# Search begun ahead of the last stores' landing, and ones multiplied around the token list

## The diff under test

The semaphores of the output phase's stores (40 early and 9 late ones of `xn2_rows`, four of `out`) now live over both phases and are cleared at the end of the kernel, with one more barrier. SyncE no longer waits for the stores at the end of the output phase. VectorE waits for the 40 early stores before its search, SyncE for those of `out` before it loads W2, and GpSimd for all before it gathers. The search's tiles are moved to the arena's start, under the blocks stored early. TensorE multiplies ones by ones, 4 times behind each of six sets of seven list matmuls and 30 times behind the last.

```diff
+X2_EARLY = 40
...
-        q_in, n_in, xb_in, base_out = four("o_qin"), four("o_nin"), four("o_xbin"), four("o_baseout")
+        q_in, n_in, xb_in, base_out = four("o_qin"), four("o_nin"), four("o_xbin"), m.base_out
...
-                sp.dma_start(m.xn2_d[b * P:(b + 1) * P, :], X2[:, b, :]).then_inc(x2_out, 16)
+                sp.dma_start(m.xn2_d[b * P:(b + 1) * P, :], X2[:, b, :]).then_inc(m.x2_early if b < X2_EARLY else m.x2_late, 16)
...
-            sp.wait_ge(x2_out, 16 * NB)
-            for u in range(4):
-                sp.wait_ge(base_out[u], 16 * len(range(u, NB, 4)))
...
-    HOT = take(NB * P // 2, BF16).rearrange("p (b q) -> p b q", b=NB)
-    PLACE = take(NB * KT // 2 + 1, BF16)[:, 0:NB * KT].rearrange("p (b t) -> p b t", b=NB)
-    LIST = take(NB * KT, BF16).rearrange("p (b k t) -> p b k t", b=NB, k=2)
-    XG = take(UP * DW).rearrange("p (b c) -> p b c", b=UP)
-    BG, TMP, RES = (take(4 * D).rearrange("p (b c) -> p b c", b=4) for _ in range(3))
...
     WT, TOKEN = take(KT), take(KT, I32)
+    HOT = take(NB * P // 2, BF16).rearrange("p (b q) -> p b q", b=NB)
+    PLACE = take(NB * KT // 2 + 1, BF16)[:, 0:NB * KT].rearrange("p (b t) -> p b t", b=NB)
+    LIST = take(NB * KT, BF16).rearrange("p (b k t) -> p b k t", b=NB, k=2)
+    assert take.at <= X2_EARLY * DW
+    XG = take(UP * DW).rearrange("p (b c) -> p b c", b=UP)
+    BG, TMP, RES = (take(4 * D).rearrange("p (b c) -> p b c", b=4) for _ in range(3))
...
             sp.dma_start(W1, a.L0_ffn_w1.rearrange("(k p) n -> p k n", p=P)).then_inc(w_in, 16)
+            for u in range(4):
+                sp.wait_ge(m.base_out[u], 16 * len(range(u, NB, 4)))
             sp.dma_start(W2, a.L0_ffn_w2.rearrange("(c p) n -> p c n", p=P)).then_inc(w_in, 16)
...
+            pool.wait_ge(m.x2_early, 16 * X2_EARLY)
+            pool.wait_ge(m.x2_late, 16 * (NB - X2_EARLY))
+            for u in range(4):
+                pool.wait_ge(m.base_out[u], 16 * len(range(u, NB, 4)))
             pool.wait_ge(token_made, 1)
...
+            def keep_busy(n, ins, signal):
+                if signal is not None:
+                    ins.then_inc(signal, 1)
+                for _ in range(n):
+                    nc.tensor.matmul(PH[:, 0, 0:P], f.ones, f.ones, start=True, stop=True)
+
             pe.wait_ge(part_listed, 1)
             for b in range(NB):
...
-            ins.then_inc(listed, 1)
+                if b % 7 == 6:
+                    keep_busy(30 if b == NB - 1 else 4, ins, listed if b == NB - 1 else None)
...
             bits = m.weight[:, :].bitcast(I32)
+            dve.wait_ge(m.x2_early, 16 * X2_EARLY)
...
+        lasting = [nc.alloc_semaphore(n) for n in ("x2_early", "x2_late", "base_out0", "base_out1", "base_out2", "base_out3")]
+        m.x2_early, m.x2_late, m.base_out = lasting[0], lasting[1], lasting[2:]
...
+        nc.clear_and_free_semaphores(lasting)
+        nc.all_engine_barrier()
```

More of the change, by code:

```diff
@@ L1452, in output_phase @@
             "o_squared", "o_rooted", "o_inverted", "o_scaled", "o_summed", "o_x1", "o_spread"))
-        x2_made, base_made, weighed, x2_out = (sem(n) for n in ("o_x2", "o_base", "o_weighed", "o_x2out"))
+        x2_made, base_made, weighed = (sem(n) for n in ("o_x2", "o_base", "o_weighed"))
         lined, tabled, begun = sem("o_lined"), sem("o_tabled"), sem("o_begun")
@@ L1688, in feed_forward_phase @@
     WT, TOKEN = take(KT), take(KT, I32)
+    HOT = take(NB * P // 2, BF16).rearrange("p (b q) -> p b q", b=NB)
[4 more added lines that the diff above has]
+    BG, TMP, RES = (take(4 * D).rearrange("p (b c) -> p b c", b=4) for _ in range(3))
+    assert take.at <= 17000
     W1 = spot(2 * FF).rearrange("p (k n) -> p k n", k=2)
```

## What the kernel has to compute

```python
xn = _layernorm(x, axis=-1)
x = x + _L0_gnn_ref(xn, ...) + _L0_mix_ref(xn[None], ...)[0]
x = x + _L0_ffn_ref(_layernorm(x, axis=-1)[None], ...)[0]

# _L0_ffn_ref
weights = (jnp.einsum('bsd,do->bso', x, wr) + br)[..., 0]
k = max(1, int(CAPACITY * s))
kk = k - 1 if k > 1 else 1
_, idx = jax.lax.top_k(weights, k)
sel_idx = idx[:, :kk]
sel = jnp.take_along_axis(x, sel_idx[:, :, None], axis=1)
h = jax.nn.gelu(jnp.einsum('bkd,dh->bkh', sel, w1) + b1)
y = jnp.einsum('bkh,hd->bkd', h, w2) + b2
y = y * w_sel[..., None]
processed = jnp.zeros_like(x).at[batch_idx, sel_idx].set(y)
return processed + x
```

## The kernel as it stood

| what | us |
|---|---|
| median of the timed runs | 1885.6 |
| lowest of the timed runs | 1881.85 |
| span of the profiled execution | 2215.2 |
| last store of the output phase issued at | 1975.4 |
| first instruction of the search at | 1980.5 |
| token list made at | 2015.9 |
| first gathered row tile transposed at | 2019.2 |
| last clear of semaphores starts at | 2214.7 |

### One profiled run, no edit

One profiled execution on the slowest core, in us unless ns is written; L12 is line 12 of the kernel. 1 busy time (PEld: TensorE's weight loads), 2 busy tenths in 40 slices (PEclk: granted clock), 3 DMA queues, 4 the chain that ended last, 5 costly groups with the idle time before them and its releaser, 6 DMA issues. The chain is left out here.

```text
span 2215.2 us, 34794 instructions
## 1 busy us (share of the span) xinstructions
PE 1811.0 (82%) x6863; PEld 1123.4 (51%) x6864; DVE 1382.6 (62%) x2648; ACT 1089.6 (49%) x2759; POOL 993.6 (45%) x1104
## 2 busy tenths in 40 slices
PE   7999954888788887887887887888788889945997
PEld 3444423555454554554554554555454548833665
DVE  5755435666766776676676666667666767973111
ACT  3444422555555554554555555555555558962221
POOL 3111243555555555555555555555555504422442
PEclk9999977888988999988888899889899899977999
DMA  7555673666666666666666566666666607961110
GB/s 243 188 187 193 209 218 111 180 183 181 194 170 188 186 190 188 187 180 182 178 188 189 168 184 192 182 175 193 180 186 190 180 26 198 242 182 36 57 57 28
DMA packets 215275, 374.91 MB, mean 169 GB/s; under 512 B 33761, under 2 KB 139466, under 8 KB 215162
## 3 DMA queue, kind: packets, MB, share of 16 engines
q0 software_dynamic: 70592, 232.25, 36.6%
q1 hardware_dynamic: 140522, 139.01, 21.1%
q10 hardware_dynamic: 4080, 2.76, 0.4%
HBM read 311.06 MB, written 63.65 MB: 169 GB/s over the span
## 5 line engine op out<-in xcount | busy, mean ns | idle before, releaser
L967 POOL DMA_INDIRECT arena<-kv_rows,source x816 | 784.7, 962 | 700.2 <-PE PACC L1116 463.6
L1096 PE MATMUL PQ<-block_rows,arena 128*128 x1664 | 579.2, 442 | 99.2 <-DVE arena L1254 38.2
L1017 ACT ACTIVATE block_rows<-PACC x832 | 319.9, 385 | 668.7 <-PE PACC L1116 246.0
L1110 PE MATMUL PACC<-arena 128*128 (+1 forms) x1664 | 626.0, 461 | 19.1 <-DVE PACC L1328 8.0
L1096 PEld LDWEIGHTS PQ<-block_rows,arena 128*128 128x128 f32 x1664 | 336.1, 217 | 184.9 <-issue 129.2
L1268 DVE TENSOR_TENSOR arena<-arena,PSM 128x1056 f32<-128x1056 f32 x208 | 259.2, 1247 | 112.8 <-remote 79.7
L1116 PEld LDWEIGHTS PACC<-arena 1*128 1x128 bf16 x832 | 76.1, 92 | 480.8 <-issue 480.8
L1110 PEld LDWEIGHTS PACC<-arena 128*128 128x128 f32 x1664 | 280.8, 207 | 62.6 <-issue 44.7
L1254 DVE TENSOR_TENSOR arena<-PQ,arena 128x1024 f32<-128x1024 f32 x208 | 254.1, 1222 | 53.0 <-issue 24.6
L1116 PE MATMUL PACC<-arena 1*128 1x1 bf16 x832 | 144.0, 173 | 167.0 <-ACT block_rows L1017 152.7
L520 PE MATMUL PP<-w_project,arena 128*128 128x512 f32 x588 | 264.9, 600 | 3.6 <-DVE arena L682 3.6
(11 more groups left out here) (267 smaller groups left out, 2050.1 us busy)
## 6 DMA issues: line engine op xcount, KB each, us to landing
arena<-rel_rows SPq DMA_DIRECT2D x104, 256.0 KB
arena<-kv_rows,source POOLq DMA_INDIRECT x832
kv_rows<-arena SPq DMA_DIRECT2D x49, 260.0 KB
w_project<-chunk_tables SPq DMA_DIRECT2D x52, 132.0 KB
xn_rows<-arena SPq DMA_DIRECT2D x49, 128.5 KB
xn_rows<-arena SPq DMA_DIRECT2D x49, 128.0 KB, 1.9
mix_v_rows<-arena SPq DMA_DIRECT2D x49, 128.0 KB
mix_k_rows<-arena SPq DMA_DIRECT2D x49, 128.0 KB
```

Source lines behind the costliest of these rows:

```text
L967: nc.gpsimd.indirect_dma_start(out=RING[:, u * GROUP + j, :], out_offset=None, in_=m.kv_d[:, :], in_offset=bass.IndirectOffsetOnAxis(ap=m. ...
L1017: nc.scalar.activation(m.QA[:, ds(w // 4, AW)], PA[:, ds(bank(w % 4), AW)], ACT.Copy).then_inc(shut, 1)
L1096: ins = nc.tensor.matmul(PQ[:, q % 2, j * D:(j + 1) * D], OHT[:, q // 2, 4 * (q % 2) + j, :], m.QA[:, ds(start, D)], start=True, stop=True)
L1110: nc.tensor.matmul(PA[:, ds(bank(v % 4), AW)], OH[:, q // 2, 4 * (q % 2) + j, :], m.arena[:, ds(place + (4 * q + j) * KVW + D, AW)], start ...
```

## Measured

The kernel needs nearly the same time, 0.18% less.

The change made the kernel slightly faster: medians of 1878.3 us against 1882.07 us, a ratio of 0.9982 with a 95% interval of 0.9974 to 0.9989, which by that ratio is 3.4 us (2.1 to 4.9 us).

What follows compares the result with a forecast made beforehand. The path was taken to run through the store wait, search, token list, first gather and first tile, then long TensorE runs. -3.7 + 0.7 - 1.5 = -4.5 us from some 1884 us gave 1879.5 us, between 1873 and 1887 in 8 of 10.

Steps and rivals of the forecast that it cites:

- the store wait: End of the output phase: SyncE's 3.7 us wait for the last stores of the output, ahead of the search, goes.
- the new waits ahead of the search and of the second weight load: VectorE's wait is for forty stores that left some twenty microseconds earlier; the second weight load has the whole search to land.
- The extra clear and barrier: Kernel's end: one more clear and barrier add about 0.7 us, with SyncE waiting at most 0.6 us in a barrier.
- The ones: TensorE, between the list's sets: four at 0.11 us or so fit beside 0.49 us of matmuls in VectorE's 1.0 us.
- The way to a slower time: List and first tile: ones of 0.21 us outlast the gather, add 5 us, lose the clock's gain; 1886 us, no own chance.
- The clock step: First tile: if thirty ones raise the clock, 32 matmuls take 3.5 or 4 us, not 6.67: 2.5 less, 1.5 counted.
- a stand of 3.8 us of ScalarE: After the first tile: the chain stands 3.8 us on an unknown queue; a fixed end there loses some clock gain.

## Review

### Why the forecast came close, and which of its terms were off

The forecast was a gain of 4.5 us: 3.7 us for the store wait and 1.5 us for the clock, less 0.7 us for one more clear and barrier. The 3.4 us measured (2.1 to 4.9) are near it, and the difference is not clear of noise.

The main cause of the gain is the wait for the output phase's last stores, which left the path. From the issue of the last store to the first instruction of the search the kernel before took 5.19 us and the change 1.44 us, 3.75 us less, and the search with the list stayed at 35.1 us. With the moved waits alone, and no ones multiplied, the kernel took 1877.28 us, a ratio of 0.9981, and the full change 0.9982.

From the last store on, the stretches of the profiles add up as follows (us; the columns are the second profile of the kernel before, the two profiles of the change, and the one with the waits alone):

| stretch | before | change, first | change, second | waits alone |
|---|---|---|---|---|
| last store issued to search | 5.19 | 1.44 | 1.45 | 1.44 |
| search to last list instruction | 35.12 | 35.10 | 35.10 | 35.10 |
| that to the first gather | 0.47 | 1.02 | 1.02 | 1.03 |
| first gather to the first tile's first matmul | 4.24 | 4.03 | 4.03 | 4.36 |
| that to the second group's first matmul | 10.79 | 9.60 | 7.98 | 9.40 |
| that to the end of the last scatter's issue | 172.61 | 172.61 | 172.61 | 172.61 |
| that to the end of the span | 8.51 | 8.97 | 8.90 | 8.95 |
| sum | 236.93 | 232.77 | 231.09 | 232.89 |

Point by point:

- The store wait was counted at 3.7 us and measured 3.75 us. That the new waits ahead of the search and of the second weight load would cost nothing was right: the search and the list took the same time to 0.02 us.
- The six new waits on GpSimd were not weighed, and this term was missing from the sum. They stand ahead of GpSimd's wait for the token list. They were met some 30 us early, and yet the first gather starts 1.02 us after VectorE's last list instruction starts, in place of 0.47 us. With those waits put on VectorE the gather was back at 0.47 us, so on GpSimd they cost 0.55 us. The change's profile has GpSimd's wait for the list as an instruction of its own, where the kernel before shows none:

```profile
L1742 POOLq EVENT_SEMAPHORE  x1: 43/43/43, 1684.2 to 1684.2; - x1
```

It takes 43 ns, and the gather starts some 0.75 us behind it. In the kernel before, and with the waits on VectorE, the gather starts 0.29 us after the last list instruction ends. The Trainium skill, Perfetto Trace Analysis, section Identifying Dependency Chains, says that an instruction that waits on multiple engines may have such semaphore instructions put in ahead of it; the trace agrees, with that row. Why the gather then starts so much later stays open.

- The extra clear and barrier were counted at 0.7 us and measured 0.4 to 0.5 us (8.9 to 9.0 us from the last scatter to the end in place of 8.51), a mis-sized term.
- The ones were to fit between the list's sets at about 0.11 us each. Four took 0.60 us in the profile, the sets still came 1.0 us apart, and the gather was not held back. The way to a slower time, ones of 0.21 us that delay the list and the first tile by 5 us, did not come about: the thirty took 2.0 to 3.4 us.
- The clock step was half right. It was said that the ones bring the clock up, and that the first tile's 32 matmuls then take about 4 us in place of 6.67. The size was right: 3.81 us where the clock stayed at 1.00. What failed is that it always stays there. Five profiles were taken of kernels with ones ahead of the tile. In four, with stands of TensorE of up to 2.5 us between the ones and the first transposes, or with hardly any where sixty ones stood in place of thirty, the clock, once up, stayed up. In one, the first profile of the change, it fell to 0.50 just after the tile began, and the tile took 5.44 us.
- What the tile costs without ones isn't fixed either, though the forecast took it as 6.67 us. It began at 0.50 both times, and it took 6.62 us in the second profile of the kernel before and 5.24 us with the waits alone, as the clock rose 5.9 and 3.0 us after the tile's first matmul. The Trainium skill, TensorE: Matmul & The Clock Gate, section What's actually happening, says that the watch on activity runs freely and doesn't restart with a kernel; these rises agree with that, as they come at different places of the same tile's work.
- The forecast took 1 us off the clock's gain for a stand of 3.8 us of ScalarE. That stand was an accident of the first profile: a second profile of the kernel before has none. So it is luck that the 1.5 us counted for the clock lies near the 1.4 us by which the change's first profile was shorter there: no stand took the rest, but the clock's fall.

So the trace counts a gain of 2.7 to 2.8 us for the moved waits (3.75 less 0.55 and 0.4 to 0.46 us), and 1.4 or 3.0 us from the first tile and its transposes, by the course of the clock. That makes 4.2 us in one profile of the change and 5.8 us in the other; timed, it is 3.4 us (2.1 to 4.9). With the waits alone, and no ones, the first tile and its transposes gained 1.3 us as well, because the clock happened to rise early; so the 1.4 us of the change's first profile can't be put down to the ones.

What stays open is how much the ones are worth in the timed runs. Alone they gave a ratio of 0.9987 (0.9976 to 0.9998), and with sixty in place of thirty the change gave 0.9962 (0.9949 to 0.9975), but the change with its thirty and without them is the same within its intervals (0.9982 and 0.9981). The course of the clock was seen in one execution of each program, or two. The timed runs give only the mean granted clock of a whole run: on average 0.9746 in 25 runs of the kernel before, 0.9772 in the 12 with the ones alone. So the clock was up for a larger share of the timed runs too, but how much of that lies in the first tile isn't shown.

### What to carry to other kernels

A wait at the end of a phase that only guards what a later phase overwrites or reads can be moved to that later user, and what it gives is how much the stretch from the last issue to the next phase's first instruction shortens: read it there. Look at the engine that starts the critical transfer before you put moved waits on it, since waits that are long met delayed the first gather here by 0.55 us on GpSimd, and cost 0.1 us on VectorE. The worth of work that only keeps the clock up must be read from several profiles, of the kernel without it too, since the clock's course differs from one execution to the next: here the first tile took 3.81 or 5.44 us with the ones, and 5.24 or 6.62 us without.

### What the runs showed of the hardware

Six waits on GpSimd, met some 30 us before, delayed the gather behind a seventh by 0.55 us. In one execution the granted clock stayed at 1.00 through 2.5 us in which TensorE did nothing and 1 us with two transposes. In another of the same program it fell after 1.5 us of standing still and 1 us with the same two transposes, just as the tile's matmuls had begun. A whole further clear of six semaphores with its barrier cost about 0.45 us at the end of the kernel.
